# Four attention layers on one core: turned scores issued ahead of the others, a rearranged beginning, one empty step, and a causal mask added on TensorE in both halves

### What does this kernel compute?

```python
# L0: cross-attention to the context, 16 heads of 8, padding mask, then LayerNorm
x = layer_norm(x + attn(x @ wq, ctx @ wk, ctx @ wv, mask) @ wo + bo)
# L1: RMSNorm, self-attention with 16 heads of 64, residual
x = x + attn(norm(x) @ wq, norm(x) @ wk, x @ wv) @ wo
# L2: block-sparse causal self-attention (a router keeps or drops blocks of 64 tokens) ...
scores = where(allowed, q @ k.T / sqrt(D), -1e9); scores = where(causal, -inf, scores)
x = x + softmax(scores) @ v @ sa_out_w + sa_out_b
# ... LC: cross-attention to the context with 16 heads of 8 ...
x = x + attn(ln(x) @ wq + bq, ctx @ wk + bk, ctx @ wv + bv) @ out_w + out_b
# ... and a feed-forward block
x = x + relu(ln(x) @ w1 + b1) @ w2 + b2
# L3: cross-attention with 16 heads of 8, then LayerNorm
x = layer_norm(x + attn(x @ Wq + bq, ctx @ Wk + bk, ctx @ Wv + bv) @ Wo + bo)
```

### What was edited?

In every half step the turned scores T of an older item are now issued ahead of S of the newest. The transpose of the maxima has its place behind both, and ScalarE's order follows (the exponential before the copy of the turned maxima). In L2 the causal and block mask, which TensorE added to T in the second half only, while VectorE took a minimum of the probabilities in the first, is added by TensorE in both halves, and the minimum is gone. At the start the first projections and splits come in pairs of sequences instead of fours, three engines share the zeroing of the key stack, one DMA instead of three brings the mask rows, and `x` and the row vectors are loaded ahead of the second half's stacks; GpSimd takes their sum at step 3 instead of step 2. There is one empty step between LC and L3 instead of two. Some of the preparing work changes its place or its bank.

```diff
-HOLES = 2
+HOLES = 1
...
-            MM = {"q": (HALVES, (HALVES[0],) + PAIRS[2:], PAIRS, PAIRS),
-                  "k": (HALVES, (HALVES[0],) + PAIRS[2:], HALVES, HALVES)}
+            MM = {"q": (PAIRS[:2] + HALVES[1:], HALVES[:1] + PAIRS[2:], PAIRS, PAIRS),
+                  "k": (PAIRS[:2] + HALVES[1:], HALVES[:1] + PAIRS[2:], HALVES, HALVES)}
...
-        def pe_scores(e, n, half, m, mhalf, turned=None):
-
-            if n is not None:
-                L, b = layer(n), n % B
-                S_ready(e, n, half)
-                for c, r, rows, i in heads(half):
-                    s_mm = e.matmul(bank(2 * half + r)[:, bt(c)], qs[rows, i, bt(b)], ks[L.slot][rows, i, bt(b)],
-                                    start=(c == 0), stop=L is not L2, skip_group_check=True)
-                if L is not L2:
-                    s_mm.then_inc(sem("S_mm"), 1)
+        def pe_scores(e, n, half, m, mhalf):
+
             if m is not None:
                 M, b = layer(m), m % B
                 T_ready(e, m, mhalf)
                 for c, r, rows, i in heads(mhalf):
                     e.matmul(bank(4 + r)[:, bt(c)], ks[M.slot][rows, i, bt(b)], qs[rows, i, bt(b)],
                              start=(c == 0), stop=False, skip_group_check=True)
...
-            if m is not None and M is L2 and mhalf:
-                for a in range(2):
-                    e.matmul(bank(4 + a), causal[:, 0, :], identB[:, :].unsqueeze(1).broadcast_to([P, 4, P]),
-                             start=False, stop=False, skip_group_check=True)
-            if turned is not None:
-                pe_mT(e, turned)
-            if m is not None:
+                if M is L2:
+                    for a in range(2):
+                        e.matmul(bank(4 + a), causal[:, :], identB[:, :].unsqueeze(1).broadcast_to([P, 4, P]),
+                                 start=False, stop=False, skip_group_check=True)
                 e.wait_ge(sem("mT_read"), m + 1)
...
                 mm.then_inc(sem("T_mm"), 1)
+            if n is not None:
+                L, b = layer(n), n % B
+                S_ready(e, n, half)
+                for c, r, rows, i in heads(half):
+                    s_mm = e.matmul(bank(2 * half + r)[:, bt(c)], qs[rows, i, bt(b)], ks[L.slot][rows, i, bt(b)],
+                                    start=(c == 0), stop=L is not L2, skip_group_check=True)
...
-                pe_scores(e, n, 0, n2, 1, n1)
+                pe_scores(e, n, 0, n2, 1)
+                ahead(s)
+                if n1 is not None:
+                    pe_mT(e, n1)
...
-        def dve_past(e, n):
-
-            p8 = probs_of(n, 0).rearrange("p (h q) -> p h q", q=P)
-            if n == B:
-                e.wait_ge(sem("masks"), 8)
-            e.wait_ge(sem("exp_done"), 2 * n + 1)
-            e.tensor_tensor(p8, p8, causal[:, 1, :].unsqueeze(1).broadcast_to([P, 8, P]), ALU.min)\
-             .then_inc(sem("past_only"), 1)
...
-            stack_dma(e, L0, "k", 0, 2, 0)
-            stack_dma(e, L0, "k", 0, 2, 1)
+            e.wait_ge(sem("ks0_zero"), 3)
+            stack_up(e, L0, "k", 0, 2)
             e.wait_ge(sem("kaug_out"), 1)
-            for k in range(3):
-                e.dma_start(ks0[8 * k + ROW_SLOT::HD, :, :], kaug[G // 2 * k:G // 2 * k + G // 2, :])\
-                 .then_inc(sem("kaug_in"), 16)
-            stack_dma(e, L0, "k", 0, 2, 2)
+            e.dma_start(ks0[ROW_SLOT::8, :, :], kaug[:, :]).then_inc(sem("kaug_in"), 16)
             stack_up(e, L0, "k", 2, 2)
             stack_up(e, L0, "q", 2, 2)
+            e.dma_start(x[:, :, :], x_d).then_inc(sem("in_x"), 16)
+            e.dma_start(wrow[:, :], wrow_d.partition_broadcast(P)).then_inc(sem("in_rows"), 16)
             stack_up(e, L0, "k", 4, 4)
             stack_up(e, L0, "q", 4, 4)
             e.dma_start(wcol[:, :], wcol_d).then_inc(sem("in_cols"), 16)
-            e.dma_start(x[:, :, :], x_d).then_inc(sem("in_x"), 16)
-            e.dma_start(wrow[:, :], wrow_d.partition_broadcast(P)).then_inc(sem("in_rows"), 16)
...
-                if s == 2:
+                if s == 3:
                     e.wait_ge(sem("in_rows"), 16)
                     for g in range(2):
                         pool_resid(e, "L0", "bo_0", 4 * g, 4, "in_x", 16)
...
-            e.memset(ks0[:, :, :].rearrange("p c t -> p (c t)").bitcast(F32), 0.0).then_inc(sem("ks0_zero"), 1)
+            e.memset(ks0[:, 0:4, :].rearrange("p c t -> p (c t)").bitcast(F32), 0.0).then_inc(sem("ks0_zero"), 1)
...
-                if 25 <= s <= 31 and s % 2:
-                    any_p2(e, L3, "q", s - 25, 2)
...
+                if 24 <= s <= 30 and s % 2 == 0:
+                    dve_rest(e, L3, "q", s - 24, 2, 2)
+                    any_p2(e, L3, "q", s - 24, 2)
```

More of the change, by code:

```diff
@@ L83, in build @@
         part_k = sb("part_k", [P, 3, T], BF16)
-        rest = sb("rest", [P, 2, HALF])
+        rest_q = sb("rest_q", [P, HALF])
+        rest_k = sb("rest_k", [P, T])
         qs = sb("qs", [P, 8, T], BF16)
@@ L107, in build @@
         kmine = sb("kmine", [P, 2])
-        kother = sb("kother", [P, 2, 2])
-        kblk = sb("kblk", [P, 2, 2])
+        kother = sb("kother", [P, 2])
+        kblk = sb("kblk", [P, 2])
         group = sb("group", [P, G])
@@ L322, in pe_scores @@
                 mm.then_inc(sem("T_mm"), 1)
+            if n is not None:
[4 more added lines that the diff above has]
+                                    start=(c == 0), stop=L is not L2, skip_group_check=True)
+                if L is L2:
+                    for j in (2 * half, 2 * half + 1):
+                        s_mm = e.matmul(bank(j), identB[:, :], causal[:, :].unsqueeze(1).broadcast_to([P, 4, P]),
+                                        start=False, stop=True, skip_group_check=True)
+                s_mm.then_inc(sem("S_mm"), 1)
         def pe_mT(e, n):
@@ L363, in pe_z, with pe_attn @@
                      start=True, stop=True).then_inc(sem("z_mm"), 1)
-        def pe_attn(e, steps, lo, hi, even, odd):
+        def pe_attn(e, steps, lo, hi, even, odd, ahead=lambda s: None):
             for s in steps:
@@ L406, in act_onT, with act_attn @@
             e.copy(onT[:, n % 2, :], o_bank(n)[:, 0:P]).then_inc(sem("onT"), 1)
-        def act_attn(e, steps, lo, hi, even, odd):
+        def act_attn(e, steps, lo, hi, even, odd, first=lambda s, half: None):
             for s in steps:
@@ L412, in act_attn @@
                     act_osum(e, n3)
+                first(s, 0)
+                if n2 is not None:
+                    act_exp(e, n2, 1)
                 if n1 is not None:
                     act_mrow(e, n1)
-                if n2 is not None:
-                    act_exp(e, n2, 1)
                 even(s)
+                first(s, 1)
                 if n1 is not None:
@@ L501, in dve_stats, with dve_attn @@
             e.bn_aggr(stats[:, b, :], stats6[:, b, :]).then_inc(sem(f"stats_{n}"), 1)
-        def dve_attn(e, steps, lo, hi, even, odd, end_of_even=lambda s: None):
+        def dve_attn(e, steps, lo, hi, even, odd, first=lambda s: None, end_of_even=lambda s: None):
             for s in steps:
                 n, n2, n3, n4 = at(s, lo, hi), at(s - 2, lo, hi), at(s - 3, lo, hi), at(s - 4, lo, hi)
+                first(s)
                 if n is not None:
@@ L563, in pe_turn, with act_turn @@
             for b in range(nb):
-                mm = e.transpose(bank(to)[:, bt(b)], (x if plain else xn)[:, b0 + b, :], identF[:, :])
+                mm = e.transpose(bank(to)[:, bt(c0 + b)], (x if plain else xn)[:, b0 + b, :], identF[:, :])
             mm.then_inc(sem(f"turn_{n}"), 1)
-        def act_turn(e, n, b0, nb, to, gain=None, bias=None, i=None):
+        def act_turn(e, n, b0, nb, to, gain=None, bias=None, i=None, c0=0):
             e.wait_ge(sem(f"turn_{n}"), (b0 // nb if i is None else i) + 1)
-            e.activation(xnT[:, b0 * P:(b0 + nb) * P], bank(to)[:, 0:nb * P], ACT.Identity,
+            e.activation(xnT[:, b0 * P:(b0 + nb) * P], bank(to)[:, c0 * P:(c0 + nb) * P], ACT.Identity,
                          scale=col(gain) if gain else 1.0, bias=col(bias) if bias else 0.0)\
@@ L586, in rest_of, with dve_raw @@
         def rest_of(name, b0, nb):
-            return rest[:, "qk".index(name), b0 % 4 * P:(b0 % 4 + nb) * P]
+            return rest_k[:, toks(b0, nb)] if name == "k" else rest_q[:, toks(b0 % 4, nb)]
         def blocks(ap, c):
             return ap.rearrange("p (b c t) -> p b c t", c=2, t=BLOCK)[:, :, c, :]
[L593 to L599, removed]
+        def dve_raw(e, b0, nb, to):
+            e.wait_ge(*L0.mm_done("k_mm", b0))
+            e.wait_ge(sem(f"in_mask{1 if b0 else 0}"), 16)
+            e.tensor_tensor(rest_of("k", b0, nb), bank(to)[:, 0:nb * P], maskbc[:, toks(b0, nb)], ALU.mult)\
              .then_inc(sem("k_raw"), 1)
@@ L610, in act_p0 @@
             if L is L0 and name == "k":
-                e.wait_ge(sem("k_raw"), b0 // 4 + 1)
```

(150 more changed lines are left out.)

102 lines of the change are left out of this document (40 added, 62 removed).

### Where does the old version spend its time?

How to read it: one execution, slowest core, us unless ns; L and a number is a source line. 1 busy time by engine, 2 the same in 40 slices (tenths; PEclk the granted TensorE clock), 3 DMA queues, 4 the chain that set the end, 5 groups by cost and what they waited for, 6 DMA issues and landing times.

```text
span 405.0 us, 10131 instructions
## 1 busy us (share of the span) xinstructions
PE 318.9 (79%) x4045; PEld 225.1 (56%) x4045; DVE 248.4 (61%) x482; ACT 213.3 (53%) x457; POOL 98.8 (24%) x268
## 2 busy tenths in 40 slices
PE   5378099898899999798777986886887977797882
PEld 2134055676687778667654543564555664575551
DVE  6445026844997565658656675678757555446864
ACT  1536046676676786678534543445555542335560
POOL 6011323330020001003238213322423321312311
PEclk9979659999999999999999998999989996679998
DMA  6343920000000000002311132202321011010000
GB/s 228 94 116 92 346 104 4 2 3 0 2 2 3 0 2 0 2 2 73 85 41 42 45 99 62 73 21 59 85 82 34 2 41 32 8 34 28 23 28 26
DMA packets 26068, 20.49 MB, mean 51 GB/s; under 512 B 3182, under 2 KB 24566, under 8 KB 25766
## 3 DMA queue, kind: packets, MB, share of 16 engines
q1 hardware_dynamic: 24566, 18.27, 15.1%
q10 hardware_dynamic: 1456, 1.58, 1.1%
HBM read 6.63 MB, written 0.52 MB: 18 GB/s over the span
## 4 chain that ended last, share of the span: by engine, by line
PE 48%; ACT 16%; DVE 14%; issue 9%; POOL 4%; SPq 3%; DMA 3%; ACTq 1%; POOLq 0%; DVEq 0%
ACT probs L832 5%; PE psum L294 4%; PE psum L345 4%; PE psum L320 4%; PE psum L705 4%; PE psum L756 4%; PE psum L731 3%; PE psum L790 3%; SPq L663 3%; ACT probs L840 3%; PE psum L302 3%; PE psum L927 3%; PE psum L950 2%; DVE maxs L465 2%; PE psum L767 2%
## 5 line engine op out<-in xcount | busy, mean ns | idle before, releaser
L465 DVE TENSOR_REDUCE maxs<-psum 128x8 f32<-128x1024 f32 x64 | 77.7, 1216 | 49.0 <-PE psum L294 34.5
L393 ACT ACTIVATE probs<-psum 128x1024 f32<-128x1024 f32 x64 | 65.5, 1023 | 48.5 <-PE psum L320 46.7
L294 PE MATMUL psum<-ks,qs 64*128 64x128 bf16 x512 | 27.2, 229 | 37.1 <-DVE rest L639 10.1
L294 PEld LDWEIGHTS psum<-ks,qs 64*128 64x128 bf16 x512 | 16.7, 98 | 54.4 <-issue 49.6
L345 PE MATMUL psum<-probs,vpad 128*32 128x128 f32 x1024 | 37.0, 288 | 0.0
L832 ACT ACTIVATE probs<-psum,maxs 128x128 f32<-128x128 f32 x128 | 34.8, 391 | 0.5 <-DVE maxs L880 0.5
L345 PEld LDWEIGHTS psum<-probs,vpad 128*32 128x32 f32 x1024 | 27.8, 115 | 13.1 <-issue 9.5
L387 ACT COPY mrow<-psum 128x128 bf16<-128x128 bf16 x32 | 8.5, 265 | 46.4 <-PE psum L326 43.1
L536 POOL TENSOR_SCALAR rstd<-stats 128x2 f32<-128x2 f32 (+1 forms) x19 | 5.2, 273 | 111.4 <-DVE stats L501 111.2
L443 POOL CAST mp<-maxs 128x16 bf16<-128x16 f32 x32 | 6.9, 215 | 93.3 <-DVE maxs L465 92.6
L302 PE MATMUL psum<-qs,ks 64*128 64x128 bf16 x512 | 26.7, 223 | 2.5 <-ACT probs L393 2.5
(11 more groups left out here) (159 smaller groups left out, 663.1 us busy)
## 6 DMA issues: line engine op xcount, KB each, us to landing
qs<-part_q SPq DMA_DIRECT2D x78, 64.0 KB, 2.0
ks<-part_k SPq DMA_DIRECT2D x30, 128.0 KB, 2.4
ks<-part_k SPq DMA_DIRECT2D x36, 64.0 KB, 2.0
wmat<-in_wmat SPq DMA_DIRECT2D x1, 1856.0 KB, 11.5
wmat<-in_wmat SPq DMA_DIRECT2D x1, 1024.0 KB, 7.3
qs<-part_q SPq DMA_DIRECT2D x6, 128.0 KB, 2.4
wrow<-in_wrow SPq DMA_DIRECT2D x1, 704.0 KB, 5.0
ctxT<-in_ctxt SPq DMA_DIRECT2D x2, 256.0 KB, 5.4
```

What stands on the lines that cost most here:

```text
L294: s_mm = e.matmul(bank(2 * half + r)[:, bt(c)], qs[rows, i, bt(b)], ks[L.slot][rows, i, bt(b)], start=(c == 0), stop=L is not L2, skip_gro ...
L393: e.activation(probs_of(n, half), bank(4, 2), ACT.Exp, scale=layer(n).scale)\
L465: e.tensor_reduce(maxs[:, n % 2, 8 * half:8 * half + 8], bank(2 * half, 2).rearrange("p (h k) -> p h k", k=P), AX.X, ALU.max, negate=True)\
```

### How long did it take before?

| what | value |
|---|---|
| time, median of 3 runs | 412.18 us (406.12 to 413.94) |
| the profiled execution | 406.76 us, span 405.0 us |
| mean granted TensorE clock | 0.928 of full speed |
| TensorE busy (matmul / weight load) | 318.9 us, 79% / 225.1 us, 56% |
| VectorE busy | 248.4 us, 61% |
| ScalarE busy | 213.3 us, 53% |
| GpSimd busy | 98.8 us, 24% |
| the chain that ended last | TensorE 48%, ScalarE 16%, VectorE 14%, issue 9%, GpSimd 4% |

### What happened to the run time?

Change in run time: -12.2%.

The changed kernel takes 359.39 us (median of 4 runs, 357.41 to 361.35) against 410.75 us before in the same comparison: a ratio of 0.878 with a 95% interval of 0.868 to 0.888, some 51 us less. The prediction said 384 us with a range of 373 to 398 us. The direction was right, the size (some 27 us) about half of what came.

What follows compares the result with a forecast made beforehand. TensorE was taken to bound the pipelined layers, with stops the change touches. Terms 8 + 4 + 12 + 6 - 3 = 27 us off 412.18 us made 385 us; it took 384 us, range 373 to 398 us.

Steps and rivals of the forecast that it cites:

- The order: T runs in gaps where S waits for evictions of borrowed banks: 18 us over about 30 gaps, 12 us counted.
- The stop behind GpSimd: Transpose of the maxima waits 9.9 us for GpSimd, behind a sum with a late load; earlier loads give 8 us back.
- The empty step: Between LC and L3: one empty step less saves about 2 us, a shorter slow-clock stretch another 4 us.
- The mask: In L2: eight more matmul pairs cost TensorE 6.8 us, VectorE loses eight minimums; charged as 3 us lost.
- The beginning: At the start S waits 6.6 us for the key stack; smaller first pieces, shared zeroing, fewer DMAs give 4 us.
- The way to a loss: Later maxima delay split, transpose and next T, 24 us over some 60 half steps; near 419 us; slower by over 2%: 0.04.

### Why was the prediction half right?

The main cause of the gain is the order of the score matmuls: the turned scores T, which the exponential reads, are issued ahead of S, from which only the maxima are taken. With S put back ahead of T in the changed kernel, it took 386.2 us instead of 359.4 us: 26.8 of the 51 us. The new order alone, in the kernel before, gave 17.4 us. Next come the earlier loads of `x` and the row vectors, with GpSimd's sum a step later (15.1 us when put back), the mask on TensorE in both halves (6.5 us) and the empty step (5.5 us). These make 53.9 us, a little more than the whole, so the parts are not independent; and S was put back with the late transpose of the maxima and ScalarE's new order left in place, which may make that run slower than the old order would be.

- **The order, foretold at 12 us.** The mechanism was right: T needs no borrowed bank and runs while S waits for one to be read out. The step that failed was the size of this term. The prediction worked out 18 us of filled waits and took a third off "since the maxima come later in exchange". They do come later, but in the changed kernel hardly anything waits for them: their transpose waited once, for 0.9 us. With the order undone S waited 21.0 us longer, close to the undiscounted 18 us. In the kernel before, the order alone took 19.7 us of idle time from S, and some came back, not so much behind the maxima as behind the normalization, for which TensorE waited 5.0 us longer. The other 8.8 us with the order undone is a term that was left out: the same 4069 matmuls kept TensorE busy for 317.2 us instead of 308.4 us, at a mean granted clock of 0.946 instead of 0.981. The clock was lower in L2, LC and L3 (0.97, 0.92 and 0.84 against 1.00, 1.00 and 0.96), where S waits longer; that the waits brought it down is read from this, and no run separates the two. The Trainium skill, "TensorE: Matmul & The Clock Gate", section "HAM oscillation — how this bites in real kernels", describes this kind of loss for a matmul kernel that waits for DMAs: each wait sends the array back to its slower clock, and that costs on top of the wait. These runs agree in kind, with 8.8 us beside 21.0 us, though the waits here are mostly for other engines and the longest of S is 2.2 us.
- **The stop behind GpSimd, foretold at 8 us.** GpSimd, which splits the maxima, first waited for the late loads and then did its sum, and TensorE stood for 9.9 us. With the loads late again the kernel took 374.5 us, 15.1 us more. The step that failed was the size: the prediction counted 8 us of the stop, and nothing for what follows it. With the loads late the stop is 11.3 us and all waits of that kind grow by 12.2 us; and up to item 7 the same 528 matmuls keep TensorE busy for 3.5 us longer, at a clock of 0.82 instead of 0.93. With the loads early GpSimd's sum of 2.48 us is still there, and no wait for it shows.
- **The empty step, foretold at 6 us.** With two empty steps put back the kernel took 364.9 us, 5.5 us more; but the make-up was another, so the agreement is partly luck. The prediction had 2 us for the step and 4 us for a shorter slow stretch behind it. With two empty steps the stretch between the maxima of LC and L3 is 3.9 us longer, and L3 takes as long as with one (46.3 and 46.4 us), although the clock behind the empty steps was 0.82 in that execution.
- **The mask, foretold as a loss of 3 us.** With the minimum back on VectorE the kernel took 365.9 us, so it is a gain of 6.5 us: the sign was wrong. The cost on TensorE is there, 4.9 us for the eight added pairs of matmuls. What failed is the other side: only V was looked at, which does not wait for the minimum. The minimum of 1.22 us stood ahead of the normalization in VectorE's order, and TensorE's transpose of the normalized output waited for that: 8.7 us in 13 cases with the minimum, 3.6 us in 7 without. That is about as much as the matmuls cost. More than half of the difference of the profiled spans (2.7 of 4.5 us) lies in L3, which has no mask, and its cause stays open.
- **The beginning, foretold at 4 us.** The first maximum began at 20.13 us instead of 21.43 us, 1.3 us earlier. The wait of 6.6 us for the key stack is gone, but TensorE now waits 3.1 us for a VectorE cast and 2.2 us for a query remainder. An earlier cast of 5.08 us beside GpSimd's memsets (last section) is the longest piece in the chain that ended last; what it cost was not tested.
- **Not foretold.** Between the first maxima of items 7 and 8, where L1 lies, are 121.8 us instead of 125.6 us, 3.8 us less. Two waits there, of a transpose for VectorE, fell from 3.8 to 0.7 us; a transpose for L2 has moved one place back in L1's loop. With the order alone changed the stretch is 124.9 us, and with the order alone undone 122.4 us, so it goes mostly with the rest of the change. No run took the move alone.
- **The way to a loss, named at 419 us,** needed the later maxima to hold up the next T. In the changed kernel T waited 0.6 us in all, for ScalarE, and never for them.

### What carries over to other kernels?

Where an engine's queue stops at an operation that waits for a borrowed buffer, put ahead of it one that is ready and that needs none. Before discounting such a gain because something else then comes later, look in the waits whether anything waits for that. Price a TensorE stop by its length and by the slow clock that the trace shows behind it, and price an operation on a busy engine by what stands behind it in that engine's order, not only by what reads its result. Where a single run confirms a sum, look in the trace whether the time came back where the sum said.

### What did the runs show of the hardware?

A cast of 128x128 elements on VectorE took 5.08 us while GpSimd zeroed buffers, in the timeline of the changed kernel's start; its like took 0.23 us right afterwards:

```profile
1.80 3.51 POOL L1019 MEMSET qs<- 128x4096 f32 x1
...
2.95 5.08 DVE L1452 CAST probs<-mu 128x128 bf16<-128x128 f32 x1
...
7.75 0.20 POOL L1024 MEMSET causal<- 128x128 bf16 x1
...
8.27 0.23 DVE L1456 CAST probs<-mu 128x128 bf16<-128x128 f32 x1
```

It began inside GpSimd's first large memset and ended at 8.03 us, 0.08 us after the sixth of a row of memsets (7.75 + 0.20 us). In the kernel before, the same cast began later and took 1.50 us. The next cast, from 8.27 us, took its 0.23 us although GpSimd was busy then too, with an affine select from 8.11 to 8.40 us. The Trainium skill, "SBUF — State Buffer", section "Who interferes with whom", says that casts on VectorE can contend with GpSimd for a shared pair of ports when their operands meet certain conditions, and that the one who comes second fully blocks for the other's whole instruction. The trace agrees as far as it goes; that the cast took through a row of GpSimd instructions, and not one, is what it adds. No run moved the memsets, so the mechanism is not shown here.
